# A gate stage reordered: statistics two groups ahead of the mixing, in a fused two-block decoder

## The chip, the cores and the metric

The program runs on one core of a Trainium2 chip. The metric is the device time of one execution in microseconds, the median of several runs; lower is better.

## The reference, cut to what matters

The reference is a decoder of two layers over x of shape (8, 256, 128): three sublayers in each, every one followed by x = layernorm(x + sublayer(x)). The change touches the gate of the second layer's first sublayer. Four sources of shape (8, 256, 4 heads, 32) stand ready there: a 5-tap filter of v ("short"), a 64-tap filter of v ("long"), the result of the delta rule ("delta"), and v itself.

```
stats    = mean, var, mean|x|, l2norm over the 32 columns of each source and head      # 16 numbers per token and head
gate_in  = concat([hidden_states broadcast over the heads (128), stats (16)])
h1       = gelu(gate_in @ mlp_w1 + mlp_b1)                  # 128 hidden units
logits   = h1 @ mlp_w2 + mlp_b2                             # 4 per token and head
probs    = 0.05 + 0.8 * softmax(logits / exp(log_temp))
o        = probs0*short + probs1*long + probs2*delta + probs3*v
o        = o * rsqrt(mean(o*o) + 1e-5) * o_norm_w
x        = layernorm(x + o @ Wo)
```

After it come a causal attention with 16 heads and a mixture of 16 experts (128 to 256 to 128), each with its residual and layernorm.

## The kernel before, in words

The 2048 tokens are worked on in G = 4 groups of 512 tokens (NT = 4 tiles of 128 tokens on the partitions). The program has two blocks, each a fixed instruction list for every engine; between them all engines meet. Every dependence is a semaphore count written by hand. An instruction that waits holds up everything behind it on its engine, so the order in which the functions stand in `gate_pe`, `gate_dve`, `gate_act`, `gate_pool` and in the SyncE list is the order of the work.

The first block holds the first layer and the delta rule. At its end SyncE writes the last delta result to DRAM (L573), TensorE computes the long filter (L273, L285), and SyncE writes it to DRAM (`long_scratch`, L1418) and waits until it has landed.

The second block starts with the gate stage. For group g:

- `gate_sp` loads the four sources (256 KB each) into one of two buffers X4[g % 2] (L1633); from g = 2 on it waits until group g-2 is mixed. Behind the loads of group 0 stands the load of the small weights (394.5 KB, L2246), for which DVE, ACT and PE wait before they begin.
- The statistics are `sums_dve` (L1638 to L1641), `centre_pool` (x minus mean, on GpSimd, L1771), `square_act` (L1740), `absolutes_dve` (L1645 to L1649), `squares_dve` (L1654 to L1660), and `lengths_act`/`lengths_dve` (root and one Newton step, L1744, L1665 to L1669). They fill `st`.
- `stats_pe` transposes `st` (L1785) into a PSUM bank, `stats_act` copies it to `stT` (L1748).
- `hidden_pe` makes, for each of the four heads in turn, a product over 128 rows (hidden_states, L1793) and one over 16 rows (the statistics of that head, on partitions 32h to 32h+15, L1795), both into one PSUM bank per head. A float32 product shows as two MATMUL instructions. `gelu_act` follows (L1753), then `logits_pe` (16 products of 4 columns, L1805).
- `logits_dve` (L1676 to L1682), `logits_act` (exp, L1757), `weights_dve` (L1687 to L1693) make the probabilities. The product of the sources with them ("mixing", L1701) is done for tiles 0 and 1 on VectorE and for tiles 2 and 3 on GpSimd, into a third buffer; `mixed_dve` adds up the four sources (L1708, L1710), which counts G.o.
- `powers_act`, `powers_dve`, `scaled_dve` normalise per head (L1761, L1763, L1715 to L1728); `scaled_pe`, `gated_pe` transpose and multiply by Wo (L804, L1144, L1817); `gated_dve` and the norm add the residual and normalise (L1734, L1049 to L1080); `gated_turn_pe` and `gated_act` transpose the result (L1825, L1767) for the attention.

The order on TensorE in the loop over g is: transposes and statistics of g+1 and Wo product of g, hidden products of g+1, the turn of g, logits of g+1. So the statistics run one group ahead, and hidden products and logits of g+1 stand between the Wo product of g and the start of group g+1 on VectorE. After g = 0 and g = 1 some projections of the attention (L822, L832) are slipped in, with casts on ACT (L1157, L1160) and subtractions on GpSimd (L1187, L1189).

Of the kernel before, what the change touches and what calls it, by code (L numbers as in the profile page):

```python
# [13 lines left out]
P = 128  # L14
# [58 lines left out]

NLORA = 5 * P
# [13 lines left out]
def decoder(nc, A, out):  # L88

    ctx = ExitStack()  # L90
    with ctx:
# [38 lines left out]
        ident = w("ident")  # L130

# [81 lines left out]
        LT, TTf, Tf = (pair2[:, n, :].rearrange("p (m c) -> p m c", c=P) for n in range(3))  # L213
        stk2 = [stk, pair2[:, 0:2, :].rearrange("p n c -> p (n c)").bitcast(BF16).rearrange("p (n g t) -> p n g t", n=2, g=HG)]
# [1176 lines left out]
        def _(sp):  # L1391
# [132 lines left out]
        def _(pe):  # L1524
# [32 lines left out]
            for k in range(G):  # L1557
# [9 lines left out]
                    "G.soft": 8, "G.pexp": 1, "G.mixD": 2, "G.mixP": 2, "G.sum2": 1, "G.o": 1, "G.osq": 1, "G.oss": 2,  # L1567
# [5 lines left out]
        MW = s2("MW", [P, MCOLS])  # L1573
        X4 = [pair2[:, n, :].rearrange("p (t s c) -> p t s c", t=NT, s=4) for n in range(2)]
        xm = pair2[:, 2, :].rearrange("p (t s c) -> p t s c", t=NT, s=4)
# [26 lines left out]
        def mw(name):  # L1602
            return MW[:, MAT[name][0]:MAT[name][1]]

# [24 lines left out]
        def gate_sp(sp, g):  # L1629
            if g >= 2:  # L1630
                sp.wait_ge(*at("G.o", Now(g - 2), 1))
            for n, src in enumerate((sh_d, ll_d, dl_d, v_d)):
                sp.dma_start(X4[g % 2][:, :, n, :], src[:, g * NT:(g + 1) * NT, :]).then_inc(sem(f"src{g % 2}"), 16)  # L1633

        def sums_dve(dve, g):
            i, x4 = Now(g), whole(X4[g % 2])
            dve.wait_ge(sem(f"src{g % 2}"), 64 * (g // 2 + 1))
            nc.vector.tensor_reduce(gs1[:, :], x4, AX.X, ALU.add).then_inc(sem("G.sum"), 1)  # L1638
            dve.wait_ge(*at("G.sum", i, 1))
            nc.vector.tensor_scalar(gmean[:, :], gs1[:, :], 1.0 / DV, None, ALU.mult).then_inc(sem("G.mean"), 1)  # L1640
            nc.vector.tensor_scalar(stat(0), tsh(gs1), 1.0 / DV, None, ALU.mult).then_inc(sem("G.st"), 1)  # L1641

        def absolutes_dve(dve, g):
            i, x4 = Now(g), whole(X4[g % 2])
# [39 lines left out]
        def weights_dve(dve, g):  # L1684
# [10 lines left out]
            for t in (0, 1):  # L1695
                mix(nc.vector, g, t).then_inc(sem("G.mixD"), 1)

        def mix(eng, g, t):

            p = pr[:, t * NH:(t + 1) * NH, :].rearrange("p h (s o) -> p s h o", o=1).to_broadcast([P, 4, NH, DV])  # L1700
            return eng.tensor_tensor(xm[:, t, :, :].rearrange("p s (h d) -> p s h d", d=DV),  # L1701
                                     X4[g % 2][:, t, :, :].rearrange("p s (h d) -> p s h d", d=DV), p, ALU.mult)

        def mixed_dve(dve, g):
            i = Now(g)
            dve.wait_ge(*at("G.mixD", i, 2))
            dve.wait_ge(*at("G.mixP", i, 2))
            nc.vector.tensor_tensor(x2s, xm[:, :, 0:2, :], xm[:, :, 2:4, :], ALU.add).then_inc(sem("G.sum2"), 1)  # L1708
# [60 lines left out]
        def centre_pool(pool, g):  # L1769
            pool.wait_ge(*at("G.mean", Now(g), 1))  # L1770
            nc.gpsimd.tensor_tensor(whole(xc[:, :, :, :]), whole(X4[g % 2]), col(gmean[:, :]).to_broadcast([P, NS, DV]), ALU.subtract).then_inc(sem("G.xc"), 1)  # L1771

        def mix_pool(pool, g):
            pool.wait_ge(*at("G.soft", Now(g), 8))
            for t in (2, 3):
                mix(nc.gpsimd, g, t).then_inc(sem("G.mixP"), 1)

        def stats_pe(pe, g):
# [3 lines left out]
            if g >= 2:  # L1782
                pe.wait_ge(*at("G.gT", Now(g - 2), 1))
# [4 lines left out]
        def hidden_pe(pe, g):  # L1788
            i = Now(g)
            pe.wait_ge(*at("G.stT", i, 1))  # L1790
            for h in range(NH):
                o = bkB[:, h // 2, h % 2, :]
                nc.tensor.matmul(bank_b(o), mw("mlp_w1"), x_of(STEPS2 + g), start=True, stop=False)  # L1793
                r = slice(32 * h, 32 * h + 16)
                nc.tensor.matmul(o, MW[r, MAT["mlp_w1s"][0]:MAT["mlp_w1s"][1]], stT[r, :], start=False, stop=True).then_inc(sem("G.h1"), 1)  # L1795
# [24 lines left out]
        def gated_turn_pe(pe, g):  # L1820
            pe.wait_ge(*normed("n3", STEPS2 + g))
            if g + 1 < G:
                pe.wait_ge(*at("G.stT", Now(g + 1), 1))
# [4 lines left out]
        def gate_pe(pe):  # L1828
            project_pe(pe, "k", STEPS2)
            stats_pe(pe, 0)  # L1830
            hidden_pe(pe, 0)
            logits_pe(pe, 0)
            for g in range(G):
                scaled_pe(pe, g)
                if g + 1 < G:
                    stats_pe(pe, g + 1)
                gated_pe(pe, g)
                if g + 1 < G:
                    hidden_pe(pe, g + 1)
                gated_turn_pe(pe, g)  # L1840
                if g + 1 < G:
                    logits_pe(pe, g + 1)
# [7 lines left out]
        def gate_dve(dve):  # L1850
            sums_dve(dve, 0)
            absolutes_dve(dve, 0)
            squares_dve(dve, 0)
            lengths_dve(dve, 0)
            for g in range(G):
                more = g + 1 < G
                logits_dve(dve, g)
                if more:
                    sums_dve(dve, g + 1)
                weights_dve(dve, g)  # L1860
                if more:
                    absolutes_dve(dve, g + 1)
                mixed_dve(dve, g)
                powers_dve(dve, g)
                if more:
                    squares_dve(dve, g + 1)
                scaled_dve(dve, g)
                if more:
                    lengths_dve(dve, g + 1)
# [3 lines left out]
        def gate_act(act):  # L1873
# [6 lines left out]
            stats_act(act, 0)  # L1880
            gelu_act(act, 0)
            for g in range(G):
                more = g + 1 < G
                logits_act(act, g)
                if g == 1:
# [3 lines left out]
                if more:  # L1889
                    square_act(act, g + 1)  # L1890
                powers_act(act, g)
                if more:
                    lengths_act(act, g + 1)
                emptied_act(act, ("on", g), oT[:, :], bkD[:, :])
                if more:
                    stats_act(act, g + 1)
                norm_root(act, ("n3", s + g))
                if more:
                    gelu_act(act, g + 1)
# [9 lines left out]
        def gate_pool(pool):  # L1909
            centre_pool(pool, 0)  # L1910
            parts_pool(pool, STEPS2, 1)
            for g in range(G):
                if g + 1 < G and g != 1:
                    centre_pool(pool, g + 1)
                if g == 1:
                    parts_pool(pool, STEPS2, 0)
                    parts_pool(pool, STEPS2 + 1, 1)
                    centre_pool(pool, g + 1)
                mix_pool(pool, g)
# [177 lines left out]
        def up_pe(pe, n):  # L2097
# [5 lines left out]
            for f in range(HID):  # L2103
                if n >= 2:
                    pe.wait_ge(sem("M.relu"), 2 * (n - 2) + f + 1)
                c = MAT["W1"][0] + (e * HID + f) * P
                nc.tensor.matmul(bank_b(bkB[:, n % 2, f, :]), MW[:, c:c + P], x_of(STEPS2 + g), start=True, stop=True).then_inc(sem("M.up"), 1)  # L2107

        def biases_pe(pe, g):
            pe.wait_ge(*((sem("M.first"), g) if g else (sem("A.ov"), CORE["ov"] * ALL)))  # L2110
            pe.wait_ge(*emptied("cw", STEPS2 + g))
            for t in range(NT):
                mm = nc.tensor.matmul(bkC[:, t * P:(t + 1) * P], cwT[:, g, t * P:(t + 1) * P], MW[0:NE, MAT["eb2"][0]:MAT["eb2"][1]],
# [3 lines left out]
        def down_pe(pe, n):  # L2117
# [4 lines left out]
            for t in range(NT):  # L2122
                for f in range(HID):
                    c = MAT["W2"][0] + (e * HID + f) * P
# [118 lines left out]
        def _(sp):  # L2243
            experts_from = MAT["W1"][0]
            gate_sp(sp, 0)
            sp.dma_start(MW[:, 0:experts_from], A["MW"][:, 0:experts_from]).then_inc(sem("load_MW"), 16)  # L2246
            gate_sp(sp, 1)
            side_sp(sp, STEPS2, 1)
            gate_sp(sp, 2)
            side_sp(sp, STEPS2, 0)  # L2250
            gate_sp(sp, 3)
            for n in range(4):
                r = slice(32 * n, 32 * n + 32)
                sp.dma_start(MW[r, experts_from:], A["MW"][r, experts_from:]).then_inc(sem("load_experts"), 16)
# [29 lines left out]
        def _(dve):  # L2284
            dve.wait_ge(sem("st_zero"), 1)
            dve.wait_ge(sem("load_MW"), 16)
# [10 lines left out]
        def _(act):  # L2297
            act.wait_ge(sem("load_MW"), 16)
# [8 lines left out]
        def _(pe):  # L2307
            pe.wait_ge(sem("load_MW"), 16)
# [142 lines left out]
```

## Time and profile before

| | us |
|---|---|
| median of 3 runs (lowest, highest) | 1373.17 (1361.21, 1376.34) |
| profiled execution, its own time | 1372.64 |
| its span in the trace | 1370.9 |
| PE busy | 1024.3 (75%) |
| DVE busy | 696.3 (51%) |
| ACT busy | 519.0 (38%) |
| POOL busy | 169.6 (12%) |

The span is the time between the first and the last instruction in the trace; the execution takes 1.7 us more. PE stands for TensorE, DVE for VectorE, ACT for ScalarE, POOL for GpSimd, SP for SyncE. All times in the text are counted from the start of the span. The second block begins at 754.87 and the gate stage ends at 960.36, with the last copy of L1767.

### The profile page before, as it was taken

The page shows a single profiled execution, that of the slowest core. Times are in us where ns is not written, and L with a number is a line of the kernel's source. Part 1 is how long each engine was busy: PE and PEld are TensorE (multiplying, and loading weights), DVE is VectorE, ACT ScalarE, POOL GpSimd, SP SyncE. Part 2 cuts the span into 40 slices and gives each one's busy share as a digit, 9 for nine tenths or more (in the row PEclk, how much of TensorE's full clock was granted, in tenths as well). Part 3 has the DMA queues.
Part 4 walks back from the last instruction along what each step waited for, and adds up shares of the span by engine and source line. Part 5 has one row for each costly group of instructions (what it writes and reads, how often), then busy time and mean ns, then how long its engine had stood idle before and what let it go on. Part 6 is the DMA issues. An engine that isn't in the chain of part 4 may idle for free. (4 is left out here: it accounts for less than half of the span.)

```text
span 1370.9 us, 30098 instructions
## 1 busy us (share of the span) xinstructions
PE 1024.3 (75%) x12934; PEld 718.3 (52%) x12934; DVE 696.3 (51%) x1858; ACT 519.0 (38%) x798; POOL 169.6 (12%) x134
## 2 busy tenths in 40 slices
PE   4788778777656797888667436644678788999997
PEld 2455554444334595857656123232455556777775
DVE  2367667778757334444432354464466644443343
ACT  1255566675621311313111223222356543343332
POOL 1111111111013102121200211111011000000000
PEclk9999999998977889878859556556699989999999
DMA  5722333231003000000301410801132100000000
GB/s 155 121 66 47 71 71 70 48 59 36 1 1 139 11 16 4 9 17 11 70 3 40 108 31 21 178 1 23 26 69 61 25 1 1 1 9 1 9 9 8
DMA packets 42310, 56.40 MB, mean 41 GB/s; under 512 B 3385, under 2 KB 38970, under 8 KB 39362
## 3 DMA queue, kind: packets, MB, share of 16 engines
q1 hardware_dynamic: 42178, 54.48, 17.4%
q8 instruction: 103, 1.69, 0.5%
q14 instruction: 29, 0.24, 0.1%
HBM read 39.79 MB, written 14.68 MB: 40 GB/s over the span
## 5 line engine op out<-in xcount | busy, mean ns | idle before, releaser
L971 DVE TENSOR_REDUCE mx<-bkA 128x4 f32<-128x512 f32 (+1 forms) x192 | 200.6, 1045 | 125.6 <-PE bkA L900 89.1
L1134 ACT ACTIVATE wide<-bkB 128x1024 f32<-128x1024 f32 x192 | 163.1, 880 | 100.2 <-PE bkB L937 71.1
L2215 ACT ACTIVATE pair<-bkB,MW 128x512 f32<-128x512 f32 x128 | 81.1, 684 | 149.6 <-PE bkA L2125 148.2
L2125 PEld LDWEIGHTS bkA<-MW,pair 128*128 128x128 f32 x1024 | 124.4, 193 | 25.1 <-issue 24.1
L2174 DVE SCALAR_TENSOR_TENSOR pair<-bkA,cw,pair 128x128 f32<-128x128 f32 x256 | 72.1, 345 | 125.9 <-PE bkA L2125 125.9
L2125 PE MATMUL bkA<-MW,pair 128*128 128x128 f32 x1024 | 126.0, 276 | 0.0
L2107 PE MATMUL bkB<-XT,MW 128*128 128x512 f32 x256 | 120.5, 593 | 0.0
L924 PE MATMUL bkB<-nmT,sel 64*128 64x256 bf16 (+1 forms) x768 | 72.7, 268 | 0.2 <-ACT nmT L1126 0.2
L892 PE MATMUL bkA<-ops 48*128 48x256 bf16 (+1 forms) x384 | 38.7, 285 | 31.3 <-DVE mx L971 25.5
L2107 PEld LDWEIGHTS bkB<-XT,MW 128*128 128x128 f32 x256 | 43.5, 190 | 31.7 <-issue 31.7
L804 PE MATMUL bkD<-W,wide 128*128 128x128 f32 x16 | 4.5, 435 | 74.1 <-DVE wide L1728 74.1
L662 DVE TENSOR_TENSOR Tc<-Tc,bkB 128x256 f32<-128x256 f32 x32 | 13.5, 421 | 88.2 <-PE bkB L474 88.2
L892 PE MATMUL bkA<-pair 48*128 48x256 bf16 (+1 forms) x384 | 35.6, 265 | 23.0 <-DVE mx L971 18.6
L1187 POOL TENSOR_TENSOR ops<-ops,ups 128x512 f32<-128x512 f32 x22 | 25.5, 1158 | 214.9 <-ACT ups L1157 214.9
L958 PE MATMUL bkC<-wide,ops 128*32 128x256 f32 (+1 forms) x768 | 49.3, 378 | 0.0
L958 PE MATMUL bkC<-wide,pair 128*32 128x256 f32 (+1 forms) x768 | 46.9, 364 | 0.1
L522 PE MATMUL bkA<-W,pair 128*128 128x64 f32 x384 | 44.0, 274 | 0.0
L522 PEld LDWEIGHTS bkA<-W,pair 128*128 128x128 f32 x384 | 43.7, 192 | 0.0
L804 PEld LDWEIGHTS bkD<-W,wide 128*128 128x128 f32 x16 | 2.9, 217 | 77.5 <-DVE wide L1728 77.5
L474 PE MATMUL bkB<-Xs,TcT 32*32 32x32 f32 x2048 | 30.6, 214 | 16.2 <-issue 16.2
L822 PE MATMUL bkD<-XT,W 128*128 128x512 f32 x48 | 37.2, 867 | 7.3 <-DVE ups L1007 5.9
L474 PEld LDWEIGHTS bkB<-Xs,TcT 32*32 32x32 f32 x2048 | 26.4, 126 | 30.5 <-issue 29.4
(360 smaller groups left out, 1995.0 us busy)
## 6 DMA issues: line engine op xcount, KB each, us to landing
stack_scratch<-ups SPq DMA_DIRECT2D x24, 384.0 KB, 2.5
ops<-stack_scratch SPq DMA_DIRECT2D x84, 64.0 KB
pair<-stack_scratch SPq DMA_DIRECT2D x84, 64.0 KB
ops<-in_taps SPq DMA_DIRECT2D x2, 2048.0 KB, 9.8
MW<-in_MW SPq DMA_DIRECT2D x4, 1024.0 KB, 17.6
ops<-stack_scratch SPq DMA_DIRECT2D x12, 192.0 KB
pair<-stack_scratch SPq DMA_DIRECT2D x12, 192.0 KB
W<-in_W SPq DMA_DIRECT2D x1, 2179.0 KB, 8.7
```

The source lines that it names most:

```text
L474: mm = nc.tensor.matmul(bank[r, m, :], left[r, m, :], right[r, m, :], start=True, stop=True, skip_group_check=True)
L522: mm = nc.tensor.matmul(Z_bank[:, t, :, h, :], (LT if n + 1 < NU else TTf)[:, m, :], (zb if n else vkb)[:, t, :, h, :], start=True, stop=True)
L822: nc.tensor.matmul(bank_b(bkD[:, :]) if of_x else bkD[:, :], w(f"{p}_{name}"), x_of(s) if of_x else c_of(s), start=True, stop=True).then_i ...
L892: mm = nc.tensor.matmul(o[a][:, hh, :], stk[r, 0, 2 * u + hh, c0:c0 + P], stk[r, 1, 2 * u + hh, b * S:b * S + kw], start=hh == 0, stop=not ...
L924: nc.tensor.matmul(o[a][:, hh, :], sel16[r, 2 * u + hh, :], nmT[r, :, :].rearrange("c t q -> c (t q)")[:, q0:S], start=hh == 0, stop=False ...
L958: mm = nc.tensor.matmul(bkC[32 * c:32 * c + 32, uu * S + q0:(uu + 1) * S], vaug2[s % 2][:, 2 * b + kt, a * HG + 2 * u + hh, :], pT[:, n % ...
L971: nc.vector.tensor_reduce(mx[:, b, qt, :, 2 * u:2 * u + 2], bkA[:, :, 0:2 * kw].rearrange("q a (h k) -> q a h k", h=2), AX.X, ALU.max).the ...
L1134: nc.scalar.activation(pT[:, n % 2, kt, :, 0:wd], bkB[:, kt, :, 0:wd], ACT.Exp, scale=SCALE).then_inc(sem("A.exp"), 1)
L2107: nc.tensor.matmul(bank_b(bkB[:, n % 2, f, :]), MW[:, c:c + P], x_of(STEPS2 + g), start=True, stop=True).then_inc(sem("M.up"), 1)
L2125: mm = nc.tensor.matmul(bkA[:, n % 2, t * P:(t + 1) * P], hr[:, n % 2, f, t * P:(t + 1) * P], MW[:, c:c + P], start=f == 0, stop=f == HID ...
L2174: nc.vector.scalar_tensor_tensor(out=acc[:, g % 2, t, :], in0=bkA[:, n % 2, t * P:(t + 1) * P], scalar=cw[:, g, t, e:e + 1], in1=acc[:, g ...
L2215: nc.scalar.activation(hr[:, n % 2, f, :], bkB[:, n % 2, f, :], ACT.Relu, bias=mw("eb1")[:, 2 * (n % NE) + f:2 * (n % NE) + f + 1]).then_i ...
```

## The change

- **Loads.** The small weights (789 columns) go into a part of the tile W that is free once the first block has made 16-bit copies of it; their load stands in the first block's SyncE list behind `side_sp(1, 1)`. The short, delta and v sources of groups 0, 1 and 2 (nine loads) are issued in the first block too, behind the write of the last delta result and ahead of the write of `long_scratch`. The second block loads only the long source of groups 0 to 2, and all four of group 3 once group 0 is mixed.
- **Buffers.** X4 has three buffers; the mixing writes its result over its source. All four tiles are mixed on VectorE, none on GpSimd.
- **Order.** Statistics run two groups ahead: those of groups 0 and 1 come first, and in the loop those of g+2. Hidden products and logits of g+1 stand at the start of the loop on TensorE, ahead of the transposes of g; on ACT the square of g+2 and the gelus of g+1 come directly behind the exp of g. The centring of all groups on GpSimd stands ahead of two pairs of its other subtractions.
- **Hidden products.** The four products over 128 rows come first, before the wait for `stT`; behind it the four products over 16 rows, on four row tiles.

```diff
+            sp.wait_ge(s_const, 6)
+            sp.dma_start(MA, A["MW"][:, 0:EXPERTS_FROM]).then_inc(sem("load_MA"), 16)
...
+            sp.wait_ge(*at("D.uz", Now(G - 1), 2))
+            sp.wait_ge(sem("v_out"), 16 * G)
+            sp.wait_ge(sem("sh_out"), 16 * G)
+            sp.wait_ge(sem("free"), 16 * (G - 1))
+            for g in range(G - 1):
+                for n, src in ((0, sh_d), (2, dl_d), (3, v_d)):
+                    sp.dma_start(X4[g][:, :, n, :], src[:, g * NT:(g + 1) * NT, :]).then_inc(sem(f"src{g}"), 16)
             sp.wait_ge(sem("L.outD"), FB)
...
         def gate_sp(sp, g):
-            if g >= 2:
-                sp.wait_ge(*at("G.o", Now(g - 2), 1))
+            if g >= 3:
+                sp.wait_ge(*at("G.o", Now(g - 3), 1))
...
         def sums_dve(dve, g):
+            if g:
+                dve.wait_ge(*at("G.stT_ps", Now(g - 1), 1))
...
-            for t in (0, 1):
+            for t in range(NT):
                 mix(nc.vector, g, t).then_inc(sem("G.mixD"), 1)
...
-        def mix_pool(pool, g):
-            pool.wait_ge(*at("G.soft", Now(g), 8))
-            for t in (2, 3):
-                mix(nc.gpsimd, g, t).then_inc(sem("G.mixP"), 1)
...
         def hidden_pe(pe, g):
+            if g:
+                pe.wait_ge(*at("G.gelu", Now(g - 1), NH))
+            for h in range(NH):
+                nc.tensor.matmul(bank_b(o_of(h)), mw("mlp_w1"), x_of(STEPS2 + g), start=True, stop=False)
             pe.wait_ge(*at("G.stT", i, 1))
             for h in range(NH):
-                o = bkB[:, h // 2, h % 2, :]
-                nc.tensor.matmul(bank_b(o), mw("mlp_w1"), x_of(STEPS2 + g), start=True, stop=False)
                 r = slice(32 * h, 32 * h + 16)
...
@@ gate_pe
             for g in range(G):
-                scaled_pe(pe, g)
-                if g + 1 < G:
-                    stats_pe(pe, g + 1)
-                gated_pe(pe, g)
                 if g + 1 < G:
                     hidden_pe(pe, g + 1)
+                    logits_pe(pe, g + 1)
+                scaled_pe(pe, g)
+                gated_pe(pe, g)
+                if g + 2 < G:
+                    stats_pe(pe, g + 2)
                 gated_turn_pe(pe, g)
-                if g + 1 < G:
-                    logits_pe(pe, g + 1)
...
@@ gate_dve
+            for g in (0, 1):
+                sums_dve(dve, g)
+                absolutes_dve(dve, g)
+                squares_dve(dve, g)
+                lengths_dve(dve, g)
             for g in range(G):
                 logits_dve(dve, g)
                 if more:
-                    sums_dve(dve, g + 1)
+                    sums_dve(dve, g + 2)
+                    absolutes_dve(dve, g + 2)
                 weights_dve(dve, g)
+                mixed_dve(dve, g)
...
@@ gate_act
             stats_act(act, 0)
+            square_act(act, 1)
+            lengths_act(act, 1)
             gelu_act(act, 0)
+            stats_act(act, 1)
             for g in range(G):
                 logits_act(act, g)
+                if more:
+                    square_act(act, g + 2)
+                if g + 1 < G:
+                    gelu_act(act, g + 1)
                 if g == 1:
                     part_act(act, s, 0, 1)
...
@@ gate_pool
+            for g in range(1, G):
+                centre_pool(pool, g)
+            parts_pool(pool, STEPS2, 0)
+            parts_pool(pool, STEPS2 + 1, 1)
```

## Rows read from the trace of the kernel before

**Rows 1.** Stretches: bounds, length, busy us of each engine, PEclk, DMA share, GB/s

```profile
core 0: us, PE busy (x) PEld busy (x) DVE busy (x) ACT busy (x) POOL busy (x), PEclk, DMA share, GB/s
754.87:960.36 205.49, 102.01 (x288) 55.52 (x288) 101.74 (x228) 56.87 (x78) 36.31 (x23) 0.55 0.26 60
777.60:800.70 23.10, 23.01 (x48) 10.89 (x48) 0.00 (x0) 5.32 (x7) 0.00 (x0) 0.50 0.16 26
826.20:836.40 10.20, 10.20 (x34) 4.05 (x33) 4.20 (x20) 4.71 (x7) 0.00 (x0) 0.99 0.01 2
983.20:1117.00 133.80, 105.66 (x1754) 73.03 (x1748) 87.92 (x263) 78.04 (x118) 15.47 (x13) 0.94 0.22 46
```

**Rows 2.** Chain that ended last, group 0: start us, us, what

```profile
756.93 5.17 DMA MW<-in_MW
...
762.54 2.30 DVE xqT L1638
...
765.13 3.65 POOL xc L1771
...
775.87 1.13 PE bkA L1785 x4
...
777.66 2.07 PE bkB L1793 x2
...
793.75 6.93 PE bkC L1805 x32
```

**Rows 3.** The same chain, last group

```profile
937.42 0.24 DVE la L1676
...
942.97 1.24 DVE wide L1708
...
947.15 0.27 DVE or L1722
...
949.75 1.13 PE bkD L804 x4
...
958.62 1.13 PE bkA L1825 x4
```

**Rows 4.** The same chain, between groups 0 and 1

```profile
840.30 1.93 PE bkD L822 x2
```

**Rows 5.** Instructions of DVE in order of time, groups 0 and 1

```profile
804.68 3.25 DVE L1691 TENSOR_TENSOR la<-le,lrec 128x64 f32<-128x64 f32 x1
...
829.96 1.11 DVE L1080 TENSOR_SCALAR xall<-y,mean,rstd 128x128 f32<-128x128 f32 x4
...
850.14 0.22 DVE L1687 TENSOR_REDUCE lsum<-le 128x16 f32<-128x64 f32 x1 [6.25 <-ACT le L1757]
```

**Rows 6.** The line of the mixing, group 0: ns min/median/max, first and last start

```profile
L1701 DVE TENSOR_TENSOR pair<-pair,pr x2: 691/1128/1565, 808.2 to 808.8; 128x512 f32<-128x512 f32 x2
```

**Rows 7.** First block, 32-row products of L466 alone: PE, PEld, PEclk, DMA

```profile
592.90:594.10 1.20, 1.20 (x16) 1.05 (x12) 0.50 0.00 0
```

**Rows 8.** Chain that ended last, in the experts' stage

```profile
1144.03 1.72 PE bkB L2107 x4
```

**Rows 9.** SyncE's DMA issues in order of time

```profile
737.01 0.38 SPq L573 DMA_DIRECT2D delta_scratch<-y  x1
747.49 0.60 SPq L1418 DMA_DIRECT2D long_scratch<-wide  x1
```

**Rows 10.** DMA issues from 690 to 1000: KB each, median us to landing

```profile
long_scratch<-wide SPq DMA_DIRECT2D x1, 1024.0 KB, 6.9
...
pair<-long_scratch SPq DMA_DIRECT2D x4, 256.0 KB, 3.1
```

**Rows 11.** The stretch in which eight source loads and the weights move

```profile
756.00:764.00 8.00, 1.86 (x2) 0.50 (x2) 1.46 (x1) 0.37 (x2) 0.76 (x1) 0.50 0.98 303
```

**Rows 12.** ACT in order of time, and a group of the page

```profile
877.18 1.28 ACT L1753 ACT_TABLE_LOAD   x1
878.48 0.69 ACT L1753 ACTIVATE h1T<-bkB,MW 128x512 f32<-128x512 f32 x1
...
L1187 POOL TENSOR_TENSOR ops<-ops,ups 128x512 f32<-128x512 f32 x22 | 25.5, 1158 | 214.9 <-ACT ups L1157 214.9
```

More of the change, by code:

```diff
@@ L72 @@
 MCOLS = _n
+EXPERTS_FROM = MAT["W1"][0]
 NLORA = 5 * P
@@ L213, in decoder @@
         LT, TTf, Tf = (pair2[:, n, :].rearrange("p (m c) -> p m c", c=P) for n in range(3))
+        X4 = [pair2[:, n, :].rearrange("p (t s c) -> p t s c", t=NT, s=4) for n in range(3)]
         stk2 = [stk, pair2[:, 0:2, :].rearrange("p n c -> p (n c)").bitcast(BF16).rearrange("p (n g t) -> p n g t", n=2, g=HG)]
@@ L1572, in decoder @@
         xbs.append(s2("xb", [P, NT, P])[:, :, :])
-        MW = s2("MW", [P, MCOLS])
-        X4 = [pair2[:, n, :].rearrange("p (t s c) -> p t s c", t=NT, s=4) for n in range(2)]
-        xm = pair2[:, 2, :].rearrange("p (t s c) -> p t s c", t=NT, s=4)
+        MW = s2("MW", [P, MCOLS - EXPERTS_FROM])
         xc = s2("xc", [P, NT, 4, P])
@@ L1643, in absolutes_dve @@
         def absolutes_dve(dve, g):
-            i, x4 = Now(g), whole(X4[g % 2])
+            i, x4 = Now(g), whole(X4[g % 3])
             nc.vector.tensor_reduce(gsa[:, :], x4, AX.X, ALU.add, apply_absolute_value=True).then_inc(sem("G.abs"), 1)
@@ L1781, in stats_pe @@
             pe.wait_ge(*at("G.st", i, 3))
-            if g >= 2:
-                pe.wait_ge(*at("G.gT", Now(g - 2), 1))
+            if g == 1:
+                pe.wait_ge(*at("G.stT", Now(0), 1))
+            if g >= 3:
+                pe.wait_ge(*at("G.gT", Now(g - 3), 1))
             for t in range(NT):
@@ L1880, in gate_act @@
             stats_act(act, 0)
+            square_act(act, 1)
+            lengths_act(act, 1)
             gelu_act(act, 0)
+            stats_act(act, 1)
             for g in range(G):
-                more = g + 1 < G
+                more = g + 2 < G
                 logits_act(act, g)
+                if more:
+                    square_act(act, g + 2)
+                if g + 1 < G:
+                    gelu_act(act, g + 1)
                 if g == 1:
@@ L1888, in gate_act @@
                     part_act(act, s + 1, 1, 1)
-                if more:
-                    square_act(act, g + 1)
                 powers_act(act, g)
                 if more:
-                    lengths_act(act, g + 1)
+                    lengths_act(act, g + 2)
                 emptied_act(act, ("on", g), oT[:, :], bkD[:, :])
                 if more:
-                    stats_act(act, g + 1)
+                    stats_act(act, g + 2)
                 norm_root(act, ("n3", s + g))
-                if more:
-                    gelu_act(act, g + 1)
                 gated_act(act, g)
@@ L1911, in gate_pool @@
             parts_pool(pool, STEPS2, 1)
[L1912 to L1919, printed above, removed]
+            for g in range(1, G):
+                centre_pool(pool, g)
+            parts_pool(pool, STEPS2, 0)
+            parts_pool(pool, STEPS2 + 1, 1)
         by_expert = lambda a: a.rearrange("p (o e) -> p o e", o=1).to_broadcast([P, NT, NE])
@@ L2307, in _ @@
         def _(pe):
-            pe.wait_ge(sem("load_MW"), 16)
+            pe.wait_ge(sem("load_MA"), 16)
             gate_pe(pe)
```

65 lines of the change are left out of this document (30 added, 35 removed).

## The prediction

> **What bounds the kernel now.** I read the busy shares first, then the stretches, then the chain that ended last, and last the engines in order of time. The gate stage lasts 205.5 us, and no engine is busy for more than half of it: PE 102.0, DVE 101.7, ACT 56.9, POOL 36.3, with a DMA share of 0.26 [rows 1]. So latency binds it: one chain that changes engines. Its pieces show how. It waits for the small weights until 762.1, DVE makes the statistics of group 0 from 762.54, PE turns them at 775.87, makes the hidden products from 777.66 to 793.75 (16.1 us) and the logits until 800.68 [rows 2]; only then can DVE begin group 0 (I call this point of a group L). L is 800.7, 840.3 (where the next projection starts [rows 4]), 897.8 and 937.4 [rows 3]; the last group needs 22.9 us from there to the end. The cycles are 39.6, 57.5 and 39.7 us. In each, DVE ends the norm and then waits for PE: in the first it ends at 831.07 [rows 5] and is served at 840.3, 9.2 us later. The middle cycle is longer by the projections and because PE ran at half clock. Most of the stage has half clock: 0.50 while PE is without a gap on hidden products and logits, yet 0.99 at 826 [rows 1].
>
> **The change part by part.** I lay out the new stage from the durations above; the second block still begins at 754.87.
>
> *Loads.* Three long loads come first in the second block; they land in 3.1 us [rows 10]. DVE starts at about 757.8 and not at 762.54. The nine early loads carry 2.36 MB. Eight like them and the weights moved at 303 GB/s over 8 us [rows 11], so nine need 8 to 9 us from 737.4 and are in by about 747, when the long result is written at 747.49 [rows 9]. That write takes 6.9 us [rows 10] and its landing ends the first block. Bounds: no delay, or all nine still ahead of it, 9 us. I take 1 us. Each load costs about 0.5 us on SyncE, done by 743; the engine would have waited until 747.49 anyway. The small weights' load moves to the first block, where nothing on the chain waits behind it: the side loads there come seldom, and its wait (six copies at the start of DVE) is long met. 0, at most its 1 to 2 us of transfer.
>
> *Statistics of groups 0 and 1 in a row.* One set takes 13.3 us (762.54 to 775.87 [rows 2]), plus 1.1 for the turn. The second set begins only when PE has turned the first (the new wait; queued behind it is all of DVE's list). So 757.8 + 13.3 + 1.1 + 13.3 + 1.1 = 786.7. The hidden products of group 0 lie beneath the second set, so their price is nothing. The gelus wait on ACT for the second set's root (783.6), then a table load 1.3 and 4 x 0.7 [rows 12]: in step with the logits, 6.9. L0 = 793.6: **7.1 earlier**.
>
> *Hidden products.* Two products over 128 rows back to back took 1.72 us at full clock [rows 8]: 0.86 each, 1.71 at half. Four: 3.4 or 6.8. For the 16-row products the nearest row is L466, whose 32-row products go to four row tiles and four banks: 16 instructions of 256 columns in 1.2 us at half clock [rows 7], where one after another, at a quarter of the 1.7 us above each, they would need 6.8. Four at once, so the four products of 512 columns cost what one does, 1.7 at half and 0.9 at full (one at a time: 6.8 and 3.4, the other bound). I take four at once, since form and banks are alike: 8.7 us at half and 4.5 at full, against 16.1.
>
> *Mixing.* A mix on DVE took 0.69 us when first and 1.57 when GpSimd mixed too [rows 6]. Four on DVE alone: 2.7, at most 4.3. I take 2.7, because GpSimd has no work then in three groups of four. Before, the step took 3.1 (two on each engine). In the same way a two-input operation of 64 columns took 3.25 us while GpSimd centred [rows 5]. That is queued behind the centring in the new order too: after the sums of g+2 (2.7) GpSimd works 3.65 [rows 2] and the absolutes of DVE cannot end earlier. The Trainium skill ("SBUF — State Buffer", section "SBUF: two separate sides") says that VectorE and GpSimd take their common port as an exclusive lock for a whole instruction. By that rule four mixes cost DVE just what they cost alone, as in my sum; a bandwidth split would have given 4.3 and 6 us more in all.
>
> *Cycle 0.* From L0: logits 1.0, sums to the end of centring 6.4, rest of the absolutes and weights 1.1, mixing 2.7, two additions 2.0: 13.2. Squares of g+2 2.9, the head sums and root 1.1, scaling 2.6 (947.15 to 949.75 [rows 3]): 19.8. From there to the end of the norm 8.9 (949.75 to 958.62). Cycle **28.7**. PE has hidden products and logits of group 1 ready by 809 to 812, and DVE asks for PE at L0 + 19.8 = 813.4: covered, by 2 us at half clock. L1 = 822.3.
>
> *Cycle 1.* The projections stand before hidden(2) on PE, 7.6 us, and ACT's exp waits behind their copies: as before 9.8 us (840.3 to 850.14 [rows 4, 5]), now after the turn 1.1, so the weights begin at L1 + 11. Additions end at +16.8. But ACT does the gelus of group 2 first: PE 1.1 + 7.6 + 8.7 (half) = 17.4, gelus to 20.4, then casts and GpSimd subtractions (1.16 [rows 12] each), 4.2: 24.6, square and root to 26.1, scaling 28.6, tail 8.9: 37.5. At full clock the gelus end at 16.9 and the cycle is 34.0. I take the middle, **35.7**. L2 = 858.0.
>
> *Cycle 2.* Turn and projection 3.1; half: hidden to 11.9, gelus 14.7, logits to 19.5, which then holds the transposes of group 2; with the tail 28.3. Full: DVE binds, 24.6. Middle **26.5**. L3 = 884.5.
>
> *Last group.* Turn 1.1, copy, table load and exp 2.2, weights 1.1, mixing 2.7, additions 2.0, square to root 2.2, scaling 2.5, tail 8.9, turn and copy 1.8: **24.5**, against 22.9: 1.6 dearer, because its exp now waits for the turn. End 909.0.
>
> *Sum.* 7.1 + 10.9 + 21.8 + 13.2 - 1.6 = 51.4; less 1 for the long write 50.4. From the execution's own 1372.64, which is within 0.6 of the median: 1322. The 410.5 us after the gate stage I leave as they are: the experts' weights are loaded long before use, and the loads of the attention keep their distance.
>
> **The rivals.**
>
> *PE takes DVE's place.* If the 16-row products run one after another at half clock, each hidden block is 5.1 us longer. Cycle 0 stays covered; cycles 1 and 2 lengthen by 5 each over their half-clock values: 1322 + 10 + 3.6 = 1335. Against it stands [rows 7]; for it, that these have 512 columns and share banks with other products.
>
> *Full clock.* Dense products over 128 rows now stand together, 6.8 us of them. Where PE had been at dense work since 821.5 the clock stood at 0.99 from 826.2; in 777.6 to 800.7, gapless but with 16-row and 4-column products, at 0.50 [rows 1]. All of the stage at full would take 2.6 from the first logits, 1.6 of every tail and 3.7 to 5.8 of the middles: 13 less, 1309. The Trainium skill ("TensorE: Matmul & The Clock Gate", "What's actually happening") says that the throttled state is the default and sustained activity releases it. The stretch from 777.6 does not agree; by that rule alone 1309 would be likely, and I think half of it at most.
>
> *The long write is held up.* Nine loads ahead of it, 9 us: 1330.
>
> *The time is given back later.* The attention starts at another moment relative to the clock and its loads; 10 to 25 us back: 1332 to 1347.
>
> *Slower than before.* The experts' and attention stages live on full clock (0.94 over 133.8 us with PE 105.7 busy [rows 1]). If the new, shorter gate stage leaves the clock at half into them, each us of PE work there costs one more: after 51 us of such work the kernel is slower than before, and with the whole attention stretch 1322 + 106 = 1428. Against it: the old stage too ends at half clock, and the attention raised it.
>
> **How the numbers follow.** Forecast 0.60, PE in DVE's place 0.10, full clock 0.14, long write 0.07, given back 0.07, slower 0.02. The predicted time is the first's, 1322. The forecast's own clock choice is worth 4 us each way. The range takes in full clock below and the long write, PE and part of the giving back above: 1309 to 1338. One per cent is about what a measurement of this kernel can tell from none (its three runs spread over 15 us); faster by more than that holds in all cases but the slower one and the worst of giving back: 0.96, 0.02 and 0.02.
>
> **What would show it.** A gate stage of about 154 us; DVE's first sums some 3 us after the block's start; a long write of 6.9 us; all 16-row products of a group within 1.9 us; no GpSimd mixing and DVE mixes of 0.69; cycles of 29, 36 and 27 us; PE idle, not DVE, ahead of the transposes of groups 0 and 1. I am wrong if DVE waits for the logits at a group's start, if the gelus end after DVE's additions in cycle 0, or if the stretch after the gate stage is not 410 us.

## The result and the profile after

The changed kernel takes 1315.49 us in the median of 5 runs (1315.14 to 1325.52) against 1369.40 (1361.21 to 1376.34, 5 runs): a ratio of 0.9637 with a 95% interval of 0.9592 to 0.9682. Measured again with 6 runs it took 1318.25, ratio 0.9658 (0.9610 to 0.9705). The profiled execution has a span of 1313.4 us against 1370.9.

Stretches of the changed kernel: the first block, the gate stage, the logits of group 0, the hidden products of groups 1 and 3, and the rest.

```profile
0.00:751.19 751.19, 555.25 (x9302) 403.24 (x9302) 396.67 (x938) 285.68 (x445) 116.76 (x97) 0.90 0.23 52
...
751.19:904.11 152.92, 78.31 (x288) 52.88 (x288) 99.61 (x236) 55.20 (x78) 24.70 (x15) 0.60 0.30 63
785.00:791.00 6.00, 6.00 (x30) 6.00 (x30) 0.00 (x0) 2.20 (x3) 0.00 (x0) 0.50 0.00 0
791.20:798.30 7.10, 7.07 (x17) 2.66 (x17) 6.72 (x9) 0.26 (x1) 3.36 (x1) 0.67 0.00 0
857.60:863.90 6.30, 6.24 (x17) 2.23 (x15) 3.52 (x9) 3.55 (x5) 0.00 (x0) 0.76 1.01 208
904.11:1313.40 409.29, 360.04 (x3344) 257.43 (x3344) 197.86 (x692) 176.67 (x275) 16.60 (x14) 0.94 0.08 18
```

The gate stage went from 205.5 us [rows 1] to 152.9, that is 52.6 of the 57.5 us. The first block ended 3.7 earlier (751.19 against 754.87) and the time behind the stage is 409.3 against 410.5. PE is 24 us less busy in the stage with the same 288 instructions, and DVE, busy for 99.6 of 152.9 us, is now the busiest engine there.

The chain of waits of the changed kernel:

```profile
751.19 4.46 DMA pair<-long_scratch
755.77 2.30 DVE xqT L1652
...
783.67 1.12 PE bkA L1795 x4
784.78 6.63 PE bkC L1817 x32
791.44 0.24 DVE la L1690
...
799.71 2.51 DVE pair L1715 x4
...
835.06 1.84 ACT h1T L1766 x3
836.89 0.51 ACT ups L1164
837.48 1.16 POOL ups L1193
838.63 1.12 POOL ops L1191
839.78 0.62 ACT ups L1164
840.40 0.53 ACT wide L1774
```

The hidden products of groups 0 and 1, which filled 16.1 us [rows 2] and 8.4 us (826.13 to 834.54) of the chain of before, are gone from it; those of group 3 are still on it for 6.0 us (857.88 to 863.88). Cycle 1 (from 835 on) is held by ACT: gelus, casts with GpSimd between them, and only then the square for the head sums. The starts of the groups on DVE, and the hidden products on PE:

```profile
819.39 0.22 DVE L1690 TENSOR_TENSOR la<-bkC,W 128x64 f32<-128x64 f32 x1
...
853.81 0.22 DVE L1690 TENSOR_TENSOR la<-bkC,W 128x64 f32<-128x64 f32 x1
...
879.68 0.22 DVE L1690 TENSOR_TENSOR la<-bkC,W 128x64 f32<-128x64 f32 x1
...
770.01 4.55 PE L1803 MATMUL bkB<-XT,W 128*128 128x512 f32 x8
774.50 1.14 PE L1807 MATMUL bkB<-wide,W 16*128 16x512 f32 x8
...
791.26 5.94 PE L1803 MATMUL bkB<-XT,W 128*128 128x512 f32 x8
```

Four products over 128 rows take 4.2 to 5.9 us over the four groups, between the 3.4 of full clock and the 6.8 of half, and all four over 16 rows together 1.14. None of the three groups starts late for want of its logits: the norm of the group before ends and DVE goes on at once.

**One table for all traces.** "Block starts" is the start of the second block. "Wait" is from there to DVE's first sums, "first" from those to L0 (DVE's start on group 0), then come the cycles from group to group, the last group to the end of the stage, and the sum without the wait. "After, pairs" is the changed kernel with the hidden products in pairs. A cycle is read between the starts of DVE's L1676 (before) or L1690.

| kernel | block starts | wait | first | cycle 0 | 1 | 2 | last | sum |
|---|---|---|---|---|---|---|---|---|
| before | 754.87 | 7.7 | 38.2 | 39.6 | 57.5 | 39.6 | 22.9 | 197.8 |
| after | 751.19 | 4.6 | 35.7 | 27.9 | 34.4 | 25.9 | 24.4 | 148.3 |
| after, again | 756.41 | 3.0 | 35.7 | 27.9 | 34.7 | 26.4 | 24.4 | 149.1 |
| sources late | 751.49 | 5.7 | 35.7 | 27.9 | 35.2 | 25.5 | 24.4 | 148.7 |
| all loads late | 754.59 | 9.7 | 35.7 | 27.9 | 34.4 | 26.2 | 24.4 | 148.6 |
| before, row tiles | 754.76 | 7.8 | 25.6 | 36.6 | 45.2 | 36.6 | 22.9 | 166.9 |
| after, pairs | 748.95 | 2.9 | 38.9 | 31.4 | 43.0 | 35.3 | 24.4 | 173.0 |
| mixing shared | 759.99 | 4.3 | 35.7 | 28.6 | 35.6 | 26.1 | 25.1 | 151.1 |
| one row tile | 757.46 | 2.8 | 35.7 | 27.9 | 35.9 | 27.0 | 24.4 | 150.9 |
| main products twice | 752.83 | 2.9 | 35.4 | 27.9 | 38.5 | 28.3 | 24.4 | 154.6 |
| PE kept busy | 753.84 | 4.4 | 31.6 | 27.9 | 35.2 | 25.5 | 23.0 | 143.2 |
| logits 0 first | 763.33 | 2.9 | 30.3 | 28.4 | 34.4 | 26.1 | 24.4 | 143.7 |
| ACT reordered | 763.34 | 3.0 | 35.7 | 27.9 | 31.7 | 25.0 | 22.2 | 142.5 |
| both orders | 753.08 | 3.0 | 30.7 | 28.4 | 31.0 | 26.3 | 22.3 | 138.7 |

In the two traces of the change the cycles agree within 0.5 us; what wanders is the first block (749 to 763). So a reading of a few us is taken from the sum, not from the whole time. Each row is one trace.

### The profile page after: what moved, and what is told of

It reads as the page before. It is cut to its first block and busy times, and to the rows that moved or that the text cites. A ratio compares the mean times of both kernels' runs of the same rounds, so it can differ in the third digit from the quotient of the medians.

```text
span 1313.4 us, 30100 instructions
## 1 busy us (share of the span) xinstructions
PE 993.6 (76%) x12934; PEld 713.6 (54%) x12934; DVE 694.1 (53%) x1866; ACT 517.6 (39%) x798; POOL 158.1 (12%) x126
## 5 line engine op out<-in xcount | busy, mean ns | idle before, releaser
L2228 ACT ACTIVATE pair<-bkB,W 128x512 f32<-128x512 f32 x128 | 81.2, 684 | 149.2 <-PE bkA L2138 147.7
L2138 PEld LDWEIGHTS bkA<-MW,pair 128*128 128x128 f32 x1024 | 124.0, 193 | 25.1 <-issue 24.1
L2120 PEld LDWEIGHTS bkB<-XT,MW 128*128 128x128 f32 x256 | 43.6, 190 | 31.7 <-issue 31.7
L1191 POOL TENSOR_TENSOR ops<-ops,ups 128x512 f32<-128x512 f32 x22 | 25.5, 1157 | 179.8 <-ACT ups L1161 179.8
L896 PEld LDWEIGHTS bkA<-ops 48*128 48x128 bf16 x384 | 12.5, 99 | 58.6 <-DVE mx L975 42.8
L912 PE MATMUL bkA<-ident,mx 128*128 128x128 bf16 x96 | 14.3, 234 | 37.3 <-DVE mx L992 36.3
L478 PEld LDWEIGHTS bkB<-Xs,TcT 32*32 32x32 f32 x2048 | 25.9, 124 | 29.6 <-issue 29.4
```

The lines of the kernel that those rows point to most:

```text
L478: mm = nc.tensor.matmul(bank[r, m, :], left[r, m, :], right[r, m, :], start=True, stop=True, skip_group_check=True)
L896: mm = nc.tensor.matmul(o[a][:, hh, :], stk[r, 0, 2 * u + hh, c0:c0 + P], stk[r, 1, 2 * u + hh, b * S:b * S + kw], start=hh == 0, stop=not ...
L2138: mm = nc.tensor.matmul(bkA[:, n % 2, t * P:(t + 1) * P], hr[:, n % 2, f, t * P:(t + 1) * P], MW[:, c:c + P], start=f == 0, stop=f == HID ...
L2228: nc.scalar.activation(hr[:, n % 2, f, :], bkB[:, n % 2, f, :], ACT.Relu, bias=mw("eb1")[:, 2 * (n % NE) + f:2 * (n % NE) + f + 1]).then_i ...
```

## The experiments

**Sources late, all loads late.** The first puts the nine source loads back into the second block, the second the small weights as well.

```diff
-            for g in range(G - 1):
-                for n, src in ((0, sh_d), (2, dl_d), (3, v_d)):
-                    sp.dma_start(X4[g][:, :, n, :], src[:, g * NT:(g + 1) * NT, :]).then_inc(sem(f"src{g}"), 16)
...
-                if n == 1 or g >= 3:
-                    sp.dma_start(X4[g % 3][:, :, n, :], ...)
+                sp.dma_start(X4[g % 3][:, :, n, :], ...)
...
             gate_sp(sp, 0)
+            sp.dma_start(MA, A["MW"][:, 0:EXPERTS_FROM]).then_inc(sem("load_MA"), 16)     # second kernel only
             gate_sp(sp, 1)
```

> The changed kernel with the nine early source loads put back into the second block; the small weights still come early. My theory: the first sums of DVE start when all four sources of group 0 are in, some 6 us after the block's start and not 4.6, so the gate stage is 1 to 2 us longer, and the write of long_scratch takes the same 7 us from its issue to the block's end with and without the nine loads. Rival (the long write is held up by the nine loads): the first block ends up to 9 us earlier against its last products, and the time falls.

> As the one before, and the small weights' load also back in the second block, behind the four loads of group 0. My theory: the first sums at 7.7 us after the block's start as in the kernel before, so 3 us more than the changed kernel; nothing else of the gate stage moves (cycles of 28, 34 and 26 us). Rival (the early loads are most of the gain): 10 us more or above.

Measured: 1320.88 us, ratio to before 0.9649 (0.9598 to 0.9700), and 1326.01, ratio 0.9661 (0.9604 to 0.9718). The whole times do not tell them from the change. The waits do: 5.7 and 9.7 us against 4.6 and 3.0 in two traces of the change. By these single traces the early sources are worth 1 to 3 us and the early weights 4 more; the same wait is 2.8 to 4.6 in the ten traces with early loads, a spread of 1.8 us in the same instructions. The sum behind them does not move (148.7, 148.6 against 148.3 and 149.1). The second version was dearer than I expected (9.7, not 7.7). The rival that the nine loads hold up the long write falls: from the issue of that write to the block's start it is 7.4 us in before (747.49 to 754.87), after (743.83 to 751.19) and sources late (744.12 to 751.49). SyncE's issues, in the changed kernel and then in the one with late sources:

```profile
739.96 0.52 SPq L1428 DMA_DIRECT2D pair<-v_scratch  x1
743.83 0.61 SPq L1431 DMA_DIRECT2D long_scratch<-wide  x1
751.19 3.24 SPq L1645 DMA_DIRECT2D pair<-long_scratch  x3
```

```profile
744.12 0.60 SPq L1424 DMA_DIRECT2D long_scratch<-wide  x1
```

**Row tiles alone, and pairs again.** One part of the change put into the kernel before, and the same part undone in the changed kernel. The edit also moves the wait for `stT`, which only group 0 can feel, by the 0.6 us of one copy.

```diff
         def hidden_pe(pe, g):
+            for h in range(NH):
+                nc.tensor.matmul(bank_b(bkB[:, h // 2, h % 2, :]), mw("mlp_w1"), x_of(STEPS2 + g), start=True, stop=False)
             pe.wait_ge(*at("G.stT", i, 1))
             for h in range(NH):
                 o = bkB[:, h // 2, h % 2, :]
-                nc.tensor.matmul(bank_b(o), mw("mlp_w1"), x_of(STEPS2 + g), start=True, stop=False)
```

> The kernel before with one part of the change alone: four products over 128 rows first (ahead of the wait for the transposed statistics), then the four products over 16 rows. My theory: they run on four row tiles at once, the hidden block takes 8.7 us at half clock and 4.5 at full instead of 16.1 and 8.4, all on the chain: 20 to 26 us less than before. Rival (16-row products do not overlap): 2 to 5 us less, only the alternation is saved.

> The changed kernel with the hidden products made in pairs again (128 rows, 16 rows, head by head, behind the wait for the transposed statistics), at their new place. My theory: ACT's gelus of the next group stand ahead of the square on the chain, so cycle 1 and cycle 2 grow by 8 us each at half clock or 3 at full, cycle 0 by 0 to 2: 6 to 19 us more in all. Rival (DVE alone binds the cycles, PE is covered): within 2 us of the changed kernel.

Measured: 1341.41 us, ratio to before 0.9784 (0.9731 to 0.9836), with 30.9 us off the sum (expected 20 to 26); and 1339.43, ratio 0.9783 (0.9737 to 0.9830), with 24 to 25 us on the sum of the change (expected 6 to 19). Stretches of the hidden products and the logits of group 0, in the kernel before with row tiles, and then the hidden products in the changed kernel with pairs:

```profile
776.84:783.25 6.41, 6.41 (x17) 2.27 (x16) 0.00 (x0) 1.87 (x2) 0.00 (x0) 0.73 0.54 90
784.01:788.15 4.14, 4.14 (x32) 4.05 (x32) 0.00 (x0) 2.96 (x4) 0.00 (x0) 0.88 0.05 8
```

```profile
766.97:783.00 16.03, 16.03 (x17) 4.00 (x17) 10.35 (x16) 5.29 (x6) 3.64 (x1) 0.50 0.25 37
```

The column to look at is the clock. PE is busy without a gap in both, but in pairs the granted clock stays at 0.50 for all of 16.0 us, in the other three groups of that trace too, while with four products over 128 rows in a row it rises within 6.4. That is no law of pairs: in the kernel before, the clock was full through the pairs of group 1 (0.99 [rows 1]), and it rose at the first pair of group 3, while groups 0 and 2 stayed at half. The pairs of groups 2 and 3 begin behind the same transposes and Wo product; why only one of them was raised is open. Stretches of before, the pairs of group 2 and then those of group 3:

```profile
876.08:890.10 14.02, 14.02 (x16) 3.49 (x16) 2.63 (x15) 3.64 (x5) 0.00 (x0) 0.50 0.88 190
924.90:926.20 1.30, 1.30 (x4) 0.53 (x3) 0.87 (x7) 0.46 (x2) 0.00 (x0) 0.83 0.00 0
926.20:932.50 6.30, 6.30 (x14) 1.75 (x13) 1.80 (x9) 3.19 (x4) 0.00 (x0) 1.00 0.00 0
```

Regrouped, the four products over 16 rows took 1.14 us in every group, here and in the change. The gain of regrouping is then threefold: products over 16 rows beside each other, products over 128 rows at the higher clock, and logits right behind them at 4.14 us and not 6.93 [rows 2]. In the changed kernel pairs reach even cycle 0 (31.4 against 27.9), which I had called covered to within 2. There the gelus end at 807.4 and DVE waits 1.6 us for the square behind them; then the logits of group 1, ahead of the transposes of group 0 on PE, hold these until 813.58, 1.6 us after DVE was done:

```profile
806.66 6.92 PE bkC L1816 x32
813.58 0.97 PE bkD L808 x4
```

The Trainium skill ("TensorE: Matmul & The Clock Gate", "What's actually happening") says that sustained activity releases the throttle; by gapless busy time alone the stretch of 16 us does not agree.

**One row tile.** The same eight instructions, all from partitions 0 to 15; every head gets the statistics of head 0.

```diff
-                r = slice(32 * h, 32 * h + 16)
+                r = slice(0, 16)
```

> The changed kernel with all four 16-row products of a group taken from partitions 0 to 15, so on one row tile (every head gets the statistics of head 0; the work of each engine is the same). My theory: the four take 3.4 us at full clock or 6.8 at half instead of 1.1; cycle 0 covers it, cycles 1 and 2 pay 1 to 4 us each, 3 to 9 us more in all. Rival (row tiles bring nothing for 512 columns): the same span for the four products and the same time.

Measured: 1321.10 us, ratio 0.9628 (0.9562 to 0.9694). PE in order of time, group 0:

```profile
774.48 5.45 PE L1803 MATMUL bkB<-XT,W 128*128 128x512 f32 x8
779.86 3.69 PE L1807 MATMUL bkB<-wide,W 16*128 16x512 f32 x8
```

3.69 us against 1.14 for the same instructions: in the change they do run on four row tiles at once. The four took 3.69 us in every group of this trace, which is full clock. The Trainium skill ("TensorEngine Tiling (Array Packing)", "Theoretical Speedup") allows up to a factor of four for 32 rows or fewer. One after another they cost 0.86 us each here as in [rows 8], which leaves 0.25 us of 3.69 by which the last one ends late; without it the two are 3.4 and 0.9, close to four. On the sum it costs 1.8 to 2.6 us, below my 3 to 9: the clock was full at these products in every group, and the first head's gelu starts before the last product is done. Against pairs (173.0) this kernel (150.9) differs, as far as time goes, only in the order of the products: neither can overlap its 16-row ones. So of the 24 us that pairs cost, two come from the overlap of row tiles and 22 from the alternation and the half clock that went with it.

**Main products twice.** The products over 128 rows are made two times.

```diff
+            for h in range(NH):
+                nc.tensor.matmul(bank_b(o_of(h)), mw("mlp_w1"), x_of(STEPS2 + g), start=True, stop=True)
```

> The changed kernel with the four products over 128 rows made twice in every group (the first set is overwritten). My theory: cycle 0 covers the 3.4 to 6.8 us that this adds on PE; cycles 1 and 2 do not and grow by 3.4 to 6 us each: 7 to 12 us more in all, less what a higher clock in the logits gives back. Rival (DVE binds all cycles): within 2 us of the changed kernel.

Measured: 1324.58 us, ratio 0.9665 (0.9596 to 0.9735). Cycle 0 stays at 27.9, cycle 1 goes to 38.5 (+4), cycle 2 to 28.3 (+2): 5.5 to 6.3 on the sum, just below the 7 I expected. In cycle 0 PE's work has slack, in cycles 1 and 2 it has next to none (in cycle 1 of the change the products ended at 834.07 and the gelus, held by ACT's own exp, square and table load, began at 834.47).

**Mixing shared.** Tiles 2 and 3 back on GpSimd.

```diff
-            for t in range(NT):
+            for t in (0, 1):
                 mix(nc.vector, g, t).then_inc(sem("G.mixD"), 1)
...
+        def mix_pool(pool, g):
+            pool.wait_ge(*at("G.soft", Now(g), 8))
+            for t in (2, 3):
+                mix(nc.gpsimd, g, t).then_inc(sem("G.mixP"), 1)
```

> The changed kernel with the mixing of tiles 2 and 3 back on GpSimd (in place, tiles 0 and 1 on DVE). My theory: the two engines exclude each other for a whole instruction, the step takes 3.1 us instead of 2.5, so 0.6 more in each of four groups, 2 to 4 us in all. Rival (they work side by side): the step takes 2.1 us, the time falls by 1 to 2 us.

Measured: 1322.78 us, ratio 0.9632 (0.9567 to 0.9696); 2.0 to 2.8 us on the sum, as expected: 0.7 in cycle 0, about 1 in cycle 1, 0.7 in the last group, nothing clear in cycle 2. The mixing line in the changed kernel, with mixing shared, and in the kernel before where GpSimd mixed alone (group 1):

```profile
L1715 DVE TENSOR_TENSOR pair<-pair,pr x16: 684/686/694, 799.7 to 886.0; 128x512 f32<-128x512 f32 x16
```

```profile
L1715 DVE TENSOR_TENSOR pair<-pair,pr x8: 691/1126/1561, 808.2 to 895.4; 128x512 f32<-128x512 f32 x8
L1715 POOL TENSOR_TENSOR pair<-pair,pr x8: 1516/1548/1580, 808.2 to 896.3; 128x512 f32<-128x512 f32 x8
```

```profile
L1701 POOL TENSOR_TENSOR pair<-pair,pr x2: 1073/1073/1073, 858.7 to 859.8; 128x512 f32<-128x512 f32 x2
```

Alone DVE needs 0.69 for each mix and GpSimd 1.07; together DVE's second mix took 1.56 and each of GpSimd's 1.55. If no two of them ran at once, the step would take 2 x 0.69 + 2 x 1.07 = 3.5 us; it took 3.06, four on DVE 2.5. Sharing loses, if a little less than strict exclusion says.

**PE kept busy.** Products that nobody reads (`filler_pe`: n products over 128 rows and 512 columns), in three gaps of PE.

```diff
             project_pe(pe, "k", STEPS2)
+            filler_pe(pe, bkC[:, :], 14)
             stats_pe(pe, 0)
             hidden_pe(pe, 0)
+            filler_pe(pe, bkC[:, :], 7)
             stats_pe(pe, 1)
...
+                if g + 1 == G:
+                    filler_pe(pe, bkB[:, 0, 0, :], 11)
                 scaled_pe(pe, g)
```

> The changed kernel with products whose result nobody reads while PE would wait: 14 ahead of the first statistics' transposes, 7 ahead of the second, 11 ahead of the transposes of the last group. My theory: PE is then at full clock where it is on the chain, the first logits take 4.3 us and not 6.6 and the last tail 1.6 less: 3 to 5 us less. Rival (the clock does not follow such work, or the products overrun their gaps): the same or 1 to 5 us more.

Measured: 1316.69 us, ratio 0.9600 (0.9534 to 0.9666); the sum falls by 5.1 to 5.9, a little more than the 3 to 5 expected. PE in order of time:

```profile
785.67 0.66 PE L1795 MATMUL bkA<-W,wide 128*128 128x128 f32 x4 [1.03 <-DVE wide L1683]
786.16 3.63 PE L1817 MATMUL bkC<-W,h1T 128*128 128x4 f32 x32
```

The logits take 3.63 us and not 6.63, each set of statistics' transposes 0.66 and not 1.12, the last group 23.0 and not 24.4. Half clock on the chain does cost what the rows at either level say. The whole time does not show it beyond its spread.

**Logits 0 first, ACT reordered, and both.** The chain after showed two places where an order holds it. The first: logits of group 0 stand behind the transposes that wait for the second set of statistics. The second: exp of group g+1 behind the copies of group g, and the square of group 1 behind three casts.

```diff
             hidden_pe(pe, 0)
-            stats_pe(pe, 1)
             logits_pe(pe, 0)
+            stats_pe(pe, 1)
...
+            gelu_act(act, 0)
             square_act(act, 1)
             lengths_act(act, 1)
-            gelu_act(act, 0)
             stats_act(act, 1)
```

```diff
             for g in range(G):
                 more = g + 2 < G
-                logits_act(act, g)
+                if g == 0:
+                    logits_act(act, g)
...
-                if g == 1:
-                    part_act(act, s, 0, 1)
-                    part_act(act, s + 1, 1, 0)
-                    part_act(act, s + 1, 1, 1)
                 powers_act(act, g)
...
                 norm_root(act, ("n3", s + g))
+                if g + 1 < G:
+                    logits_act(act, g + 1)
                 gated_act(act, g)
...
                 if g == 1:
+                    part_act(act, s, 0, 1)
+                    part_act(act, s + 1, 1, 0)
+                    part_act(act, s + 1, 1, 1)
                     bias_act(act, "q", s + 1)
```

> The changed kernel with the logits of group 0 ahead of the second group's transposes on PE and the gelus of group 0 ahead of the second group's square on ACT. My theory: logits 0 then end while DVE is still at the statistics of group 1, so DVE begins group 0 some 34 us after the block's start and not 40.3: 5 to 6.5 us less. Rival (the extra table load and the later square give it back): within 1 us of the changed kernel.

> The changed kernel with the exp of group g+1 ahead of the copies of group g on ACT, and the three casts behind the square and root of group 1. My theory: cycle 1 is held by ACT (exp behind the projections' copies, square behind the casts) and falls by 3 to 4.5 us, the last group by 2.2, cycle 2 stays held by the hidden products and gelus: 5 to 7 us less. Rival (cycle 1 is held by PE): 2 us less, from the last group alone.

> Both of the two reorderings before this one together. My theory: they act at different places, so their gains add, 10 to 13 us less than the changed kernel. Rival (one takes the other's cover): not more than the larger of the two.

Measured: 1322.99 us, ratio 0.9593 (0.9546 to 0.9640); 1314.82, ratio 0.9554 (0.9512 to 0.9596); 1305.77, ratio 0.9490 (0.9446 to 0.9534). The sums fall by 4.6 to 5.4, 5.8 to 6.6 and 9.6 to 10.4 us. The first is a little short of my 5 to 6.5, because cycle 0 grows by 0.5; the second gains 2.7 to 3.0 in cycle 1 (I had 3 to 4.5), 0.9 to 1.4 in cycle 2 (I had nothing) and 2.2 in the last group; both together gain nearly their sum. With both, the interval of the ratio lies below those of the change (0.9592 to 0.9682 and 0.9610 to 0.9705): this version beats both kernels. Its stage, from the block's start to the last copy:

```profile
753.08:894.79 141.71, 75.89 (x288) 48.58 (x288) 101.71 (x236) 56.35 (x79) 25.82 (x15) 0.60 0.31 68
```

**The change again.**

> The changed kernel itself once more, as the measure of what a reading from one trace is worth. My theory: the gate stage is 151 to 155 us long, counted from the first sums 146 to 149; the first block's end and the time after the gate stage differ from the first trace by some us each, because the clock falls and rises at other moments. Rival (the first block's end 3.7 us earlier than before belongs to the change): the block ends at 751 again.

Measured: 1318.25 us, ratio 0.9658 (0.9610 to 0.9705). The block starts at 756.41 and not at 751.19, and the stage takes 152.1 us. So the 3.7 us of the first block do not come back, and nothing shows them to be part of the change. The first block of one more trace (logits 0 first, same instructions there) points at the clock:

```profile
0.00:763.33 763.33, 571.93 (x9302) 412.36 (x9302) 396.58 (x938) 285.32 (x446) 116.67 (x98) 0.86 0.22 51
```

The same 9302 PE instructions are busy 571.9 us at a mean clock of 0.86 here and 555.3 at 0.90 in the first trace of the change; DVE, ACT and POOL are busy as long as there. The busy time of PE is not all of it: the change again (568.4 us busy) and ACT reordered (568.5) end this block at 756.41 and 763.34. Nor is it settled that the loads have no part in the wandering: the three kernels with the small weights in their old place (before, before with row tiles, all loads late) ended it at 754.6 to 754.9, those with them early at 749 to 763.

## Why the prediction was right

The forecast was 1322, the measurement 1315.5 and 1318.3. As single runs of this kernel differ by ten, part of that closeness is luck; the stage is the better test, forecast at 154.1 us (754.87 to 909.0) and measured at 152.9 and 152.1. Step by step:

- **The bound.** One chain over all engines, with DVE waiting for PE at each group's start: right. The sum of waits that the order took away is in the cycles: 39.6, 57.5, 39.6 became 27.9, 34.4, 25.9, forecast 28.7, 35.7, 26.5.
- **Loads.** DVE was to start 2.9 after the block's start. It was 4.6 in the first trace, but 2.8 to 3.0 in seven of the nine other traces with early loads (4.3 and 4.4 in two); right, with a spread that I had not given. My 1 us for the long write was not needed, it lost nothing. The nine loads, issued from 732.48 to 740.48, were in before it, as worked out: from 743.80 to 745.00 the DMA share is 0.00.
- **Statistics in a row, L0.** 35.7 from the first sums against 35.8 in the forecast (757.8 to 793.6). Right, and it stood on the chain: the reordering took 5 us from it.
- **Hidden products.** Four row tiles at once: right, by 3.69 against 1.14 us. The rival "PE takes DVE's place" falls with it.
- **A sign of being wrong that came.** I had named it one if the gelus end after DVE's additions in cycle 0. They did, at 804.26 against 804.19, since ACT made the square of group 2 and loaded a table first. It cost nothing: the square behind them was done at 804.86, and DVE came to the head sums at 806.89.
- **Mixing.** 2.7 was 2.5. Right.
- **Cycles 1 and 2.** Held by gelus and casts on ACT in 1, by hidden products and gelus in 2: right (twice the main products added 4 and 2, ACT's order took 2.7 and about 1). The hidden blocks of these cycles took 5.2 and 6.2 us, between my 4.5 and 8.7 and below their middle of 6.6, and the cycles came out 1.3 and 0.6 shorter. The logits of group 3 did not hold the transposes of group 2, as my half-clock case had it: they ended at 869.1, DVE asked at 871.0.
- **Last group.** 24.4 against 24.5, and 1.5 dearer than before, as forecast; the exp behind the turn cost more than that, as the reordering gave back 2.2.
- **Full clock.** This rival is half true. The clock rises inside the hidden products (0.67 and 0.76), yet the transposes and Wo products, after a wait for DVE, run at half in all groups. The price was about right where it was tried: I had 2.6 for the first logits and 1.6 for a tail, and it was 3.0 and 1.4, with 0.9 more from two sets of transposes.
- **What I had not seen.** The size of one part. Regrouping the hidden products, which I priced by itself at 7.4 at half and 3.9 at full for each group, is worth 31 us alone on the kernel before, and undone 24, since the clock stayed at half through the pairs and the logits behind them. The stage's sum did not suffer: the old stage went into it as measured, and to the new block I had given a clock between the levels. That was a choice, not something worked out, and that it came out so near is luck in part.

The remaining 3.7 us by which the trace after was early lie in the first block, where PE was 6 us less busy than in before (555.25 against 561.25) at a clock of 0.90 against 0.89; that the clock is their cause is likely and not shown. How far the early loads alone would show in the whole time stays open; the spread covers them.

## What to carry to other kernels

Look where a busy engine stands idle at the start of each round, and move what it waits for in front of the work of the round before; then ask which in-order engine now holds the chain, and reorder that one too (here one order on PE and one on ACT, 10 us more). Put products of the same kind next to each other: alternating full-height and small products lost here the overlap of row tiles (2 us) and, together with the clock that stayed at half, 22 us more. Judge a change of a few microseconds by its stage in the trace when the rest of the program wanders by ten.

## What the hardware showed that I had not expected

- 16 us of gapless products at half clock when every second one had 16 rows; the same products regrouped raised the clock within 6.4 us (mean 0.73). Yet in two of four groups of the kernel before the clock was full during such pairs.
- The long source, just written to DRAM, was back and in use 2.8 to 4.6 us after the block's start, in the same instructions from trace to trace.
- Two mixes on DVE and two on GpSimd took 3.06 us, less than the 3.5 of strict exclusion (0.69 and 1.07 each, alone).
- The first block, with the same instructions on all engines but SyncE, ended between 748.95 and 763.34 us in fourteen traces.
